# Two causal attentions: later keys cleared by GpSimd after the exponential, not masked by TensorE before it

### Which function is being tuned?

```python
q = (xn @ Wq).reshape(b, n, H, DH).transpose(0, 2, 1, 3)      # n = 256, H = 16, DH = 8
dots = jnp.einsum('bhid,bhjd->bhij', q, k) * scale
causal = jnp.triu(jnp.ones((n, n), dtype=bool), k=1)
dots = jnp.where(causal, mask_value, dots)                    # -inf in the fifth block
attn = jax.nn.softmax(dots, axis=-1)
out = jnp.einsum('bhij,bhjd->bhid', attn, v)
```

### What was edited?

TensorE no longer adds the mask. After each half's exponential GpSimd multiplies, as 32-bit integers, the diagonal block's 4 x 128 elements per partition by 1 (kept) or 0 (later key), in place; the products with the values wait for GpSimd's second half, no longer for ScalarE's. A table `kept_kq` of 128 columns is added to the constants, the mask table of 64 columns goes. (The trips beyond the second that the diff also takes out of GpSimd's program were none, as a core has 2 sequences.)

```diff
--- before.py
+++ after.py
@@ -718,6 +718,7 @@
     dve_o = Steps(k, "heads_out", ["raw", "out"], BATCH + 1)
     moved = Once(k, "reciprocals_moved", range(BATCH))
     pool_s = Steps(k, "by_slot", ["vm"], BATCH)
+    cut = Steps(k, "later_keys_cut", [f"c{s}{h}" for s in range(4) for h in range(2)], BATCH) if causal else None
     k.arena.used = k.arena_kept
 
     vm = [k.arena.take(8 * 128).rearrange("p (c j f) -> p c j f", c=2, j=4) for _ in range(2)]
@@ -795,17 +796,16 @@
                         last = pe.matmul(place(sbank, g, e)[:, first:SEQ],
                                          k.cb["ident"][own, row:row + 1].to_broadcast([64, 128]),
                                          shift[jj][own, first:SEQ], start=False, stop=True, skip_group_check=True)
-                if causal:
-                    for e in range(2):
-                        last = pe.matmul(sbank[:, 2 * h + e, :, c * 128:(c + 1) * 128], k.cb["ident"],
-                                         twice(k.cb["causal_kq"]), start=False, stop=True, skip_group_check=True)
                 last.then_inc(pe_s.sem, 1)
 
             def values(i, par, s):
                 c, jj = rounds[s]
                 first = 128 if causal and c else 0
 
-                pe.wait_ge(act_s.sem, act_s.at(i, f"e{s}1"))
+                if causal:
+                    pe.wait_ge(cut.sem, cut.at(i, f"c{s}1"))
+                else:
+                    pe.wait_ge(act_s.sem, act_s.at(i, f"e{s}1"))
                 if s == 0:
                     pe.wait_ge(pool_s.sem, pool_s.at(i, "vm"))
                     pe.wait_ge(dve_o.sem, dve_o.at(i, "raw"))
@@ -975,6 +975,8 @@
         @block.gpsimd
         def _(pool):
             pool_s.prime(pool)
+            if causal:
+                cut.prime(pool)
 
             for par in range(2):
                 last = pool.memset(vm[par], 0.0)
@@ -996,11 +998,20 @@
                     last = pool.tensor_copy(own_columns(par, j)[:, :, :, at:at + HEAD_DIM], vt[:, :, :, j, :])
                 last.then_inc(pool_s.sem, 1)
 
+            def cut_later_keys(i, s):
+                c = rounds[s][0]
+                for h in range(2):
+                    pool.wait_ge(act_s.sem, act_s.at(i, f"e{s}{h}"))
+                    own = half(prob[s % 2], h)[:, :, :, c * 128:(c + 1) * 128].rearrange("p g j t -> p (g j) t")
+                    kept = k.c["kept_kq"].bitcast(U32).unsqueeze(1).to_broadcast([128, 4, 128])
+                    pool.tensor_tensor(own.bitcast(U32), own.bitcast(U32), kept, ALU.mult).then_inc(cut.sem, 1)
+
             for par in range(2):
                 trip(par, par)
-            for ii in range(1, BATCH // 2):
-                for par in range(2):
-                    trip(ii * 2 + par, par)
+            if causal:
+                for i in range(BATCH):
+                    for s in range(4):
+                        cut_later_keys(i, s)
             if beside is not None:
                 beside.spread(pool, range(8))
 
@@ -3561,6 +3572,7 @@
         "sum_to_head": np.eye(128, k=-HEAD_DIM, dtype=f),
         "sum_row": (feature[:, None] % 16 >= 8).astype(f),
         "head_row": (feature[:, None] % 16 < 8).astype(f),
+        "kept_kq": np.where(feature[:, None] > feature[None, :], 0, 1).astype(np.uint32).view(f),
     }
 
     inv = (1.0 / 10000.0 ** (np.arange(0, 8, 2, dtype=f) / f(8))).astype(f)
@@ -3571,7 +3583,7 @@
     c["rot_pairs"], c["cos_pairs"], c["sin_pairs"] = rotation(8, True), np.cos(pairs), np.sin(pairs)
     token = np.arange(128)
     later = token[None, :] > token[:, None]
-    b = {"ident": eye, "ones": np.ones((128, 128), f), "causal_qk": np.where(later, NEG, 0), "causal_kq": np.where(later.T, NEG, 0)}
+    b = {"ident": eye, "ones": np.ones((128, 128), f), "causal_qk": np.where(later, NEG, 0)}
     b = {name: bf16_pairs(a) for name, a in b.items()}
     return c, b
```

### What did one profiled run look like?

How to read it: one execution, slowest core, us unless ns; L and a number is a source line. 1 busy time by engine, 2 the same in 40 slices (tenths; PEclk the granted TensorE clock), 3 DMA queues, 4 the chain that set the end, 5 groups by cost and what they waited for, 6 DMA issues and landing times. The chain is left out here.

```text
span 895.5 us, 16460 instructions; the slowest of 8 cores (889.8 to 895.5 us)
## 1 busy us (share of the span) xinstructions
PE 781.7 (87%) x6471; PEld 547.6 (61%) x6471; DVE 536.4 (60%) x853; ACT 523.1 (58%) x962; POOL 301.5 (34%) x223
## 2 busy tenths in 40 slices
PE   7488788888889799899898899899888998787997
PEld 5354456666567477477645477467645886455876
DVE  2784699999944855854633855754742515552514
ACT  4456587888835766765454765765444831344731
POOL 0259888888811731630100740650110000000000
PEclk9889999999999999999999999999999899999899
DMA  8162001110031201200000300301300300000300
GB/s 265 42 207 72 13 24 31 36 39 28 7 114 42 54 1 39 58 1 1 1 2 23 72 2 18 77 1 65 129 2 1 97 1 1 0 1 2 96 1 13
DMA packets 20525, 37.52 MB, mean 42 GB/s; under 512 B 3936, under 2 KB 15840, under 8 KB 19808
## 3 DMA queue, kind: packets, MB, share of 16 engines
q1 hardware_dynamic: 20448, 36.46, 14.2%
HBM read 25.37 MB, written 1.61 MB: 30 GB/s over the span
## 5 line engine op out<-in xcount | busy, mean ns | idle before, releaser
L3248 DVE TENSOR_TENSOR_SCAN arena<-banks,arena 128x1024 f32<-128x1024 f32 x64 | 140.6, 2267 | 2.1 <-ACT banks L3159 2.1
L3273 POOL TENSOR_TENSOR arena<-arena 128x1024 f32<-128x1024 f32 x56 | 130.6, 2357 | 20.1 <-ACT arena L3165 19.9
L1908 POOL TENSOR_TENSOR arena<-arena 128x512 f32<-128x512 f32 x32 | 51.2, 1600 | 88.7 <-DMA arena<-arena 88.7
L3159 ACT ACTIVATE banks<-banks 128x1020 f32<-128x1020 f32 x64 | 64.6, 1009 | 23.5 <-PE banks L3019 22.8
L131 PE MATMUL banks<-w_constants_norm 128*128 128x256 bf16 x473 | 64.9, 278 | 9.3 <-PEq L2806 5.9
L1277 ACT ACTIVATE arena<-banks,arena 128x256 f32<-128x256 f32 x128 | 57.7, 474 | 25.1 <-PE banks L1236 22.9
L556 DVE TENSOR_REDUCE arena<-banks 128x4 f32<-128x1024 f32 (+1 forms) x48 | 49.8, 1045 | 33.1 <-PE banks L543 27.8
L3165 ACT COPY arena<-banks 128x512 f32<-128x512 f32 x112 | 60.5, 597 | 5.8 <-PE banks L3043 5.7
L131 PEld LDWEIGHTS banks<-w_constants_norm 128*128 128x128 bf16 x473 | 46.3, 100 | 26.7 <-issue 14.9
L1236 PE MATMUL banks<-Z,arena 128*128 128x256 f32 x256 | 61.7, 400 | 0.0
L1246 PE MATMUL banks<-arena 128*128 128x256 f32 x256 | 60.4, 392 | 0.0
(11 more groups left out here) (354 smaller groups left out, 1653.6 us busy)
## 6 DMA issues: line engine op xcount, KB each, us to landing
arena<-arena SPq DMA_DIRECT2D x48, 128.0 KB, 2.3
arena<-in_l_ffn SPq DMA_DIRECT2D x1, 4197.0 KB, 14.9
arena<-scratch_g SPq DMA_DIRECT2D x16, 256.0 KB, 7.1
w_l_ffn<-in_l_ffn SPq DMA_DIRECT2D x1, 3864.5 KB, 18.1
arena<-in_term_picks SPq DMA_DIRECT2D x2, 1536.0 KB, 10.5
arena<-arena SPq DMA_DIRECT2D x32, 64.0 KB, 2.0
w_ssm_scan<-in_ssm_scan SPq DMA_DIRECT2D x1, 1545.5 KB, 18.2
arena<-scratch_d SPq DMA_DIRECT2D x64, 16.0 KB, 1.8
```

The source lines that it names most:

```text
L1908: pool.tensor_tensor(half[b][:, g, :], half[b][:, g, :], sin_w, ALU.mult).then_inc(sides[b].sem, 1)
L3159: act.activation(bank, bank, ACT.Exp).then_inc(decayed.sem, 1)
L3248: dve.tensor_tensor_scan(own(n), line(decay_bank[n % 2]), own(n), 0.0, ALU.mult, ALU.add)\
L3273: pool.tensor_tensor(four(h[par][:, m * 1024:m * 1024 + 1024]), four(buffer_of(t, n)), Bs[par].unsqueeze(1).to_broadcast([128, 4, SEQ]), A ...
```

### What were the times without the change?

| what | before |
|---|---|
| median of 3 runs, lowest, highest | 898.14, 897.71, 915.05 us |
| profiled execution: own time; span of its slowest core | 897.3 us; 895.5 us |
| TensorE busy, matmuls | 781.7 us (87%), 6471 |
| TensorE weight loads busy | 547.6 us (61%) |
| VectorE busy | 536.4 us (60%) |
| ScalarE busy | 523.1 us (58%) |
| GpSimd busy, instructions | 301.5 us (34%), 223 |
| granted TensorE clock, mean of the 8 cores' range | 0.965 to 0.973 |
| mask products of the change (L800) | 64, median 278 ns |
| window 447 to 477 us (third block's attention stage): PE, DVE, ACT, POOL busy | 27.73, 9.91, 15.92, 2.15 us |
| window 650 to 692 us (has the fifth block's): PE, DVE, ACT, POOL busy | 37.29, 13.79, 18.31, 4.06 us |

### What was predicted before the run?

TensorE's stream was taken to bound two attention stages, in the second pass with the scores-exponential-values loop. Some 4 us freed a stage, nearly all returned as GpSimd waits, left 0.3 us each, 0.6 us in all: 897.5 us, range 893 to 912 us.

### Faster or slower?

Run time stayed within half a per cent, down by 0.37%.

| what | before | after |
|---|---|---|
| median, 11 runs each | 897.71 us | 893.68 us |
| ratio after / before, 95% interval | | 0.9963 (0.9952 to 0.9975) |
| the same once more, with the experiments | 895.52 us (7 runs) | 888.67 us (4 runs) |
| its ratio, 95% interval | | 0.9919 (0.9900 to 0.9939) |
| profiled execution: time; span of the slowest core | 897.3; 895.5 us | 895.0; 893.2 us |

The ratios leave out the disturbed executions of both kernels. The last row is read from the timeline of each core. It is the same in both stages and on all eight cores to 0.02 us, so it is a far sharper measure of the change than the time of the kernel.

The account below looks back on a forecast made before the run.

Parts of the forecast that it names:

- within 2%: Whole kernel: time stays within 2% of before, chance 0.81; faster by over 2% 0.01, slower by over 2% 0.18.
- The ceiling: Both attention stages: mask products hold TensorE's stream 5.1 us a stage, 10.2 us in all, 1.1%, the most to gain.
- Some 4 us a stage: Attention stages: part of the 5.1 us falls into waits for VectorE's maxima and ScalarE, so some 4 us count.
- 2.3 us for the first pass: Second pass's first exponential ends perhaps 2.3 us earlier, at 461.4 us instead of about 463.7 us.
- The price of a GpSimd product: Attention stages: each of 16 GpSimd products of 128x512 a stage takes 1.35 us, an estimate between 1.26 and 1.60 us.
- Nearly all given back: Second pass: eight GpSimd products end at 472.2 us, last values began at 472.5 us; 0.3 us a stage stay.
- fit beside TensorE: First pass of each attention stage: the added GpSimd products fit beside TensorE's work.
- The way to the slow side: Both stages: at 2.5 us a product GpSimd alone sets 40 us, ending 17 us later; about 932 us.

### Why was the prediction right, and which steps missed?

The prediction was 897.5 us, with a range of 893 to 912 us and 0.81 on "within 2%". Measured were 893.7 us (ratio 0.9963) and, in a second comparison, 888.7 us (ratio 0.9919). The first is near the low end of the range and the second below it, though beside a kernel before that was itself 2 us faster there. That the time fell into the range is in part luck: two errors in the second pass worked against each other, as shown below, and the forecast saw 0.6 us of a gain of 4.0 us.

**Main cause.** The change frees TensorE in two attention stages, and gives half of it back in waits for GpSimd. Without mask and without GpSimd's products a stage takes 23.07 us, with the mask alone 26.20 us, with the products alone 24.67 us. So the masks held 3.13 us a stage, the products cost it 1.60 us, and 1.53 us a stage stay, 3.1 us in all, on every core. Outside the stages the part between them is 1.3 us shorter on one core and up to 2.0 us on others, at a granted clock of 1.00 instead of 0.98; the last part differs from one session to the next by more than that.

**The ceiling, right.** The prediction read that 32 mask products a stage hold TensorE's stream for 16 x 0.32 = 5.1 us, so that over 2% was out of reach. What leaving them out brought was 3.13 us of it.

**"Some 4 us a stage" freed, too much.** 3.13 us were measured with the GpSimd products left out. 2.11 us came in the first pass (15.44 to 13.33 us), 1.02 us in the second (10.77 to 9.75 us), where TensorE then waits for ScalarE (0.53 and 0.52 us ahead of the last scores). The prediction had said 2.3 us for the first pass, so most of its error lay in the second, which was given the remaining 1.7 us.

**The price of a GpSimd product, the step that failed.** It was taken as 1.35 us, between two float products of the same size in the trace (1.26 and 1.60 us). It measured 1.09 us, 1.05 us from start to start. The float form of the very same product takes 1.09 us too, so integers are neither dear nor cheap here. A nearer row was at hand in the trace of the kernel before, a product of 128x512 with a broadcast constant, of 1.16 us:

```profile
L1919 POOL TENSOR_TENSOR arena<-arena,w_constants 128x512 bf16<-128x512 f32 x32 | 37.0, 1157 | 26.0 <-DVE arena L1829 26.0
```

The mean of 1.60 us belongs to a group whose single products last 1.27 to 1.77 us; why those last longer was not tested. The Trainium skill, page "GPSIMD Engine Reference", section "3.1 Elementwise — side-by-side cycle accounting", gives about 2.6 cycles per element for an elementwise instruction with two inputs and, in section "1. Specifications", a clock of 1.2 GHz; an estimate from it is 512 x 2.6 / 1.2 = 1.11 us, and the trace agrees with 1.09 us.

**Nearly all given back, wrong in size and with a wait left out.** The prediction let eight products of 1.35 us, one behind the other from the second pass's first exponential on, end 0.3 us before the last values had begun before, and so kept 0.3 us a stage. With the measured 1.05 us the same sum gives some 2.6 us a stage and not 1.53 us, so that the price alone does not explain the result. The sum had left out a wait: it took it that exponentials come faster than GpSimd clears, but after its fourth product GpSimd waited 0.71 us for ScalarE. ScalarE's next scores stood, in TensorE's order, behind values that had waited 0.91 us for GpSimd. It also began 0.3 us later than forecast: 15.42 us after the stage's first score product, not 15.1 us. 15.42 + 4.25 + 0.71 + 4.25 = 24.63 us is the end of the last product, and the last values begin at 24.68 us. The dear product and the missing wait partly cancelled.

The direction was right: 1.60 us of 3.13 us a stage go back, 0.34 us in the first pass (13.33 to 13.67 us), where GpSimd starts only when its layout of the values is done, and 1.26 us in the second (9.75 to 11.01 us). The prediction had taken it that in the first pass they fit beside TensorE; they nearly do. The second pass is by itself 0.24 us longer than before (11.01 against 10.77 us), and all of the gain left is the first pass's. With the masks kept and the products added a stage grew by 0.89 us, all in the second pass.

**The way to the slow side, right as a mechanism.** It said that at 2.5 us a product GpSimd alone would set both stages. With the product made twice, some 2.1 us a pair, it did: 34.7 us of products with hardly a gap, a stage of 37.68 us, the kernel at 915.1 us.

**Nothing was counted outside the stages, a term left out.** Between the two stages the same matmuls took 180.4 us before and 179.1 us after on one core, at granted clocks of 0.98 and 1.00. Before, two short windows between the stages stand at half the clock (0.50 and 0.51), that is at 1.2 instead of 2.4 GHz; after, both are at 1.00. The Trainium skill, page "TensorE: Matmul & The Clock Gate", section "What's actually happening", says that the default state is the throttled one and activity releases it; the idle-heavy stage with the doubled products agrees, at a granted clock of 0.78 and 0.75 on two of its cores (445 to 484 us), against 1.00 in the same window of the changed kernel. The shorter gap turned up in all four traces with GpSimd's products in the masks' place. But it is not the mere shortening of the stages: with neither masks nor products the stages are 1.60 us shorter still, yet the part between them has the slow stretches of before (181.0 us, 0.98), the last part is 212.2 us against 210.5 us, and the kernel took 889.1 us, no less than the changed kernel's 888.7 us. Why the stretches come and go with these programs stays open.

In the last part, where GpSimd does nothing, the changed kernel took 217.1 us on its slowest core in one execution (clock 0.94) and 210.4 us in another (0.98). The first had two stretches of some 15 us at a clock of about 0.82, which the kernel before had in that session too and no later trace has. An estimate: 30 us at 0.82 instead of 1.00 lose some 5 us of the 6.7 us between the two. But this doesn't explain the ratio: why one session found a gain of 0.4% and the other 0.8% stays open, as the kernel before wasn't traced in the second.

### What carries over to other kernels?

Work that is taken from the engine that sets the pace and given to an idle one is paid by latency, not by its sum: write down, for each pass, when the new engine can start and when the consumer would otherwise have begun. Here 34 us of new GpSimd work cost the two stages 3.2 us, and with twice as much work they were 26 us longer. Then follow the loop once round: an engine that is made to wait can hold up the one that feeds the new engine. Where a change is worth less than a per cent, compare the stage's length core by core (24.67 against 26.20 us on all eight), and then look outside the stage too: there the time of the kernel moved by as much again, so that the kernel with no GpSimd products, with stages 3.2 us shorter in all, was no faster than the changed one.

### What did the runs show of the hardware?

- GpSimd's product of 128x512 with a broadcast table took 1.09 us with 32-bit integers and with floats alike (1093 and 1092 ns).
- One and the same kernel had tails of 217.1 and 210.4 us with equal work, at mean granted clocks of 0.94 and 0.98; its median was 893.7 us in one comparison and 888.7 us in the other, and the kernel before moved only from 897.7 to 895.5 us.
- With the doubled products TensorE waited up to 3.0 us at a time for GpSimd, and the window of that stage had a mean granted clock of 0.78 on core 0. GpSimd set the stage's length there, so no cost of the lower clock shows in it:

```profile
445.00:484.00 39.00, 26.70 (x317) 13.09 (x318) 9.70 (x12) 14.65 (x22) 36.55 (x49) 0.78 0.00 1
```
